# Preparing expert weights and routing one-hots in a fused mixture-of-experts, attention, mixture-of-experts kernel: which engine does what, and when

## What was changed

- In f1 ScalarE makes the high half of a weight part (1024 columns) in one pass with the scale in it, straight from the raw weights; it no longer scales them in place first.
- GpSimd scales the raw weights in place after the high halves are made (3072 columns at once for a whole expert) and then subtracts as before.
- The three ScalarE passes of an expert no longer stand behind an item in a row, but at three places inside it; those of expert 7 move from the end of the router pass into item 0, those of the shared weights into three groups of the router pass, and the six pieces from items 7 to 9 into items 8 to 10.
- All one-hots are made on VectorE, in f1 and f2. The token number is multiplied into the lane one-hots, and the tile one-hots of a chunk come from one comparison over 16 x 78 elements.
- GpSimd splits the six whole experts ahead of the first gathers; the loads of the pieces wait for the whole decoding, and one of their buffers moves.

```diff
-def scale_weights(act, raw, parts):
-    n = len(parts) * PART
-    return act.activation(raw[:, 0:n], raw[:, 0:n], ACT.Copy, scale=WS)
-def split_weights_high(act, g, base, raw, parts):
-    for n, o_hi in enumerate(parts):
-        last = act.activation(g.wf[:, base + o_hi:base + o_hi + PART], raw[:, n * PART:(n + 1) * PART], ACT.Copy)
-    return last
+def split_weight_high(act, g, base, raw, n, o_hi):
+    return act.activation(g.wf[:, base + o_hi:base + o_hi + PART], raw[:, n * PART:(n + 1) * PART], ACT.Copy, scale=WS)
+def scale_weights(pool, raw, n, parts):
+    part = raw[:, n * PART:(n + parts) * PART]
+    return pool.tensor_scalar(part, part, WS, None, ALU.mult)
...
-        piece = [w[:, 0:PART], g.late[:, 8192:8192 + PART]]
+        piece = [w[:, 3072:3072 + PART], g.late[:, 8192:8192 + PART]]
...
-            units[7 + n // 2].append(("piece", n))
+            units[8 + n // 2].append(("piece", n))
...
-                if first and n == SHARED // 2:
-                    loading.shared_high(act)
-                if first and n == SHARED - 1:
-                    split(in_turn[0])
+                if first and 0 <= n - SHARED // 2 < len(ALL_PARTS):
+                    loading.shared_high(act, n - SHARED // 2)
...
-            def item(gi, par, nxt, y_copy):
+            def item(gi, par, nxt, y_copy, weights=()):
+                between = list(weights) + [nothing] * (3 - len(weights))
                 half(gi, par, 0)
                 if nxt:
                     x_high(gi + 1, 1 - par, None if isinstance(gi, int) and gi == 0 else 2 * gi)
                 hid_high(gi, par, 0)
+                between[0]()
                 half(gi, par, 1)
+                between[1]()
                 hid_high(gi, par, 1)
+                between[2]()
                 y_copy()
...
                 for n in range(CHUNK):
                     j = c * CHUNK + n
-                    last = dve.tensor_scalar(lane_hot[c % 2][:, n], g.lanes, slot_b[:, j:j + 1], None, ALU.is_equal)
-                    if n % BY_VECTOR == 0:
-                        last = tile_one_hot(dve, c, n)
-                last.then_inc(lanes_ok, 1)
+                    dve.tensor_scalar(lane_hot[c % 2][:, n], g.lanes, slot_b[:, j:j + 1],
+                                      g.token[:, j % TILES:j % TILES + 1], ALU.is_equal, ALU.mult)
+                dve.tensor_tensor(tile_hot[c % 2], g.lanes[:, 0:SLOT_TILES].unsqueeze(1).broadcast_to((P, CHUNK, SLOT_TILES)),
+                                  slot_a[:, c * CHUNK:(c + 1) * CHUNK].unsqueeze(2).broadcast_to((P, CHUNK, SLOT_TILES)),
+                                  ALU.is_equal).then_inc(hots_ok, 1)
...
-            before_slots = 3
             if first:
                 loading.constants(nc, pool)
-                loading.shared_low(pool)
-                for u in in_turn[:before_slots]:
+                for n in range(len(ALL_PARTS)):
+                    loading.shared_low(pool, n)
+                for u in in_turn[:n_whole]:
                     split(u)
-            pool.wait_ge(slots_ok, 1)
-            for c in range(PAIRS // CHUNK):
-                if c >= 2:
-                    pool.wait_ge(inv_ok, c - 1)
-                for n in [n for n in range(CHUNK) if n % BY_VECTOR]:
-                    last = tile_one_hot(pool, c, n)
-                last.then_inc(tiles_ok, 1)
-            if first:
-                for u in in_turn[before_slots:]:
-                    split(u)
-                pool.wait_ge(split_lo, len(in_turn) + 1)
...
-            for n in range(GATHER_AHEAD):
+            pool.wait_ge(tok_ok, 1)
+            pool.wait_ge(xn_saved, 16)
+            gather(0)
+            gather(1)
+            if first:
+                for u in in_turn[n_whole:]:
+                    split(u)
+            for n in range(2, GATHER_AHEAD):
                 gather(n)
```

More of the change, by code:

```diff
@@ L43 @@
 SAVES = (SPARSE - 3) // 2
-BY_VECTOR = 4
 PART = KD * HID
@@ L49, with split_weight_low @@
     pass
-def scale_weights(act, raw, parts):
-    n = len(parts) * PART
-    return act.activation(raw[:, 0:n], raw[:, 0:n], ACT.Copy, scale=WS)
-def split_weights_high(act, g, base, raw, parts):
-    for n, o_hi in enumerate(parts):
-        last = act.activation(g.wf[:, base + o_hi:base + o_hi + PART], raw[:, n * PART:(n + 1) * PART], ACT.Copy)
-    return last
[L65 to L71, removed]
+def split_weight_high(act, g, base, raw, n, o_hi):
[3 more added lines that the diff above has]
+    return pool.tensor_scalar(part, part, WS, None, ALU.mult)
+def split_weight_low(pool, g, base, raw, n, o_hi):
+    w = base + o_hi
+    return pool.tensor_tensor(g.wf[:, w + PART:w + 2 * PART], raw[:, n * PART:(n + 1) * PART], g.wf[:, w:w + PART], ALU.subtract)
 ALL_PARTS = (O1H, O3H, O2H)
@@ L168, in router_low, with shared_high, shared_low @@
         dve.tensor_scalar(g.nws, g.nw, WS, None, ALU.mult)
-    def shared_high(self, act):
+    def shared_high(self, act, n):
         g = self.g
         act.wait_ge(self.shared_in, 48)
[L173 to L177, removed]
+        split_weight_high(act, g, NE * WEXP, staged(g, NE), n, ALL_PARTS[n]).then_inc(self.split_hi, 1)
+    def shared_low(self, pool, n):
         g = self.g
-        pool.wait_ge(self.split_hi, 1)
-        split_weights_low(pool, g, NE * WEXP, staged(g, NE), ALL_PARTS).then_inc(self.split_lo, 1)
+        pool.wait_ge(self.split_hi, n + 1)
+        scale_weights(pool, staged(g, NE), n, 1).then_inc(self.scaled, 1)
+        pool.wait_ge(self.scaled, n + 1)
+        last = split_weight_low(pool, g, NE * WEXP, staged(g, NE), n, ALL_PARTS[n])
+        if n == len(ALL_PARTS) - 1:
+            last.then_inc(self.split_lo, 1)
 def tile_statistics(g, dve, t, stat):
@@ L323, in ffn @@
         (var_ok, std, r_rows, r_t, r_xt, r_hi, r_lo, r_mm, rt, diff_ok, e_ok, member_ok, rank_ok, slots_ok,
-         lanes_ok, tiles_ok, inv_ok, tok_ok, pos_ok, xn_saved, t_done, xt_ok, up_done, tanh_ok, s_ok, hid_ok, h_hi, h_lo, dn_done, y_sh, y_sp,
+         hots_ok, inv_ok, tok_ok, pos_ok, xn_saved, t_done, xt_ok, up_done, tanh_ok, s_ok, hid_ok, h_hi, h_lo, dn_done, y_sh, y_sp,
          added) = map(sem, (
              "var_ok", "std", "r_rows", "r_t", "r_xt", "r_hi", "r_lo", "r_mm", "rt", "diff_ok", "e_ok",
-             "member_ok", "rank_ok", "slots_ok", "lanes_ok", "tiles_ok", "inv_ok", "tok_ok", "pos_ok", "xn_saved", "t_done", "xt_ok", "up_done",
+             "member_ok", "rank_ok", "slots_ok", "hots_ok", "inv_ok", "tok_ok", "pos_ok", "xn_saved", "t_done", "xt_ok", "up_done",
              "tanh_ok", "s_ok", "hid_ok", "h_hi", "h_lo", "dn_done", "y_sh", "y_sp", "added"))
@@ L362, in unit, with highs_with @@
             if kind == "expert":
-                return in_turn.index(u), n * WEXP, staged(g, n), ALL_PARTS
-            return in_turn.index(u), (KEPT - 1 - n // 3) * WEXP, piece[n % 2], ALL_PARTS[n % 3:n % 3 + 1]
+                return n * WEXP, staged(g, n), ALL_PARTS
+            return (KEPT - 1 - n // 3) * WEXP, piece[n % 2], ALL_PARTS[n % 3:n % 3 + 1]
+        def highs_with(u):
+            return len(ALL_PARTS) + sum(len(unit(v)[2]) for v in in_turn[:in_turn.index(u) + 1])
         token_f = g.late[:, 9472:9472 + SLOT_TILES]
@@ L370, in ffn @@
         items_of_round = SHARED // len(rounds)
[L372 to L377, removed]
         block = ctx.enter_context(nc.Block())
@@ L429, in tokens_of_slots @@
             def tokens_of_slots(c):
-                pe.wait_ge(lanes_ok, c + 1)
-                pe.wait_ge(tiles_ok, c + 1)
+                pe.wait_ge(hots_ok, c + 1)
                 k, per_k = c * CHUNK // TILES, TILES // CHUNK
@@ L606, in row_high, with split_high @@
                 act.activation(xn_part(n, 0), hid[par].rearrange("p (s d) -> p s d", s=2), ACT.Copy).then_inc(r_hi, 1)
-            def split(u):
-                n, base, raw, parts = unit(u)
-                if u[0] == "expert":
+            def split_high(u, n):
+                base, raw, parts = unit(u)
+                if n == 0 and u[0] == "expert":
                     act.wait_ge(g.raw_in[u[1]], 48)
@@ L617, in split @@
                         act.wait_ge(loading.split_lo, 1)
-                else:
+                elif n == 0:
                     act.wait_ge(piece_in[u[1] % 2], 48 + 16 * (u[1] // 2 + 1))
@@ L622, in split, with highs_of @@
                         act.wait_ge(split_lo, lows_with(("expert", KEPT - 1 - u[1] // 3 + 2)))
-                scale_weights(act, raw, parts).then_inc(loading.scaled, 1)
-                act.wait_ge(loading.scaled, n + 2)
-                split_weights_high(act, g, base, raw, parts).then_inc(split_hi, 1)
+                split_weight_high(act, g, base, raw, n, parts[n]).then_inc(split_hi, 1)
+            def highs_of(item):
+                return [lambda u=u, n=n: split_high(u, n) for u in units[item] for n in range(len(unit(u)[2]))] if first else []
             if first:
@@ L687, in _ @@
             for n in range(2):
```

(40 more changed lines are left out.)

## The program it belongs to

```
x = x + 0.5 * ffn(layernorm(x))        # first part, "f1"
x = x + attention(layernorm(x))        # gated linear recurrence over time
x = x + 0.5 * ffn(layernorm(x))        # second part, "f2", same weights

def ffn(x):                            # x: [4096, 256]
    shared = (silu(x @ sw1) * (x @ sw3)) @ sw2         # 256 -> 512 -> 256
    logits = x @ router_w.T + experts_bias             # 8 experts
    rw, sel = top_k(logits, 2); rw = softmax(rw)
    moe = sum over the 2 chosen experts e of
          rw_e * (silu(x @ w1[e]) * (x @ w3[e])) @ w2[e]
    return moe + shared
```

## Where the time went without the edit

| what | value |
|---|---|
| time, median of 3 runs | 1979.51 us (1978.14 to 1980.5) |
| the profiled execution | 1981.81 us, span of its trace 1980.1 us |
| busy over the span | PE 1630.3 us, DVE 1412.5, ACT 842.2, POOL 979.1 |
| 60 to 125 us | of 65 us PE busy 44.86, DVE 36.26, ACT 38.37, POOL 16.74 |
| 125 to 160 us | of 35 us PE busy 25.80, DVE 27.18, ACT 18.12, POOL 27.23; PE clock 0.88 |
| 160 to 200 us | of 40 us PE busy 14.21, DVE 19.19, ACT 10.99, POOL 26.80; PE clock 0.66 |
| 250 to 300 us | of 50 us PE busy 50.00, DVE 24.82, ACT 23.21, POOL 22.43; PE clock 1.00 |

### One profiled run, no edit

One profiled execution on the slowest core, in us unless ns is written; L12 is line 12 of the kernel. 1 busy time (PEld: TensorE's weight loads), 2 busy tenths in 40 slices (PEclk: granted clock), 3 DMA queues, 4 the chain that ended last, 5 costly groups with the idle time before them and its releaser, 6 DMA issues. The chain is left out here.

```text
span 1980.1 us, 43135 instructions
## 1 busy us (share of the span) xinstructions
PE 1630.3 (82%) x14384; PEld 1272.2 (64%) x14385; DVE 1412.5 (71%) x4238; ACT 842.2 (43%) x1554; POOL 979.1 (49%) x1341
## 2 busy tenths in 40 slices
PE   2574999999994588888888888886177899999996
PEld 2463899999983355555555555553066799999985
DVE  6565554455559579999999999999767644444567
ACT  3553544444443334444444444443162344444432
POOL 1257444445422367777777777776003545444410
PEclk9986999999996799999999999999569999999998
DMA  9600222222326189889988988899142121212135
GB/s 187 207 1 22 65 88 95 94 95 95 95 81 194 48 231 223 229 231 226 225 218 233 231 226 221 226 233 225 32 181 97 28 64 64 64 64 64 53 118 154
DMA packets 208507, 273.67 MB, mean 138 GB/s; under 512 B 78896, under 2 KB 185904, under 8 KB 204016
## 3 DMA queue, kind: packets, MB, share of 16 engines
q1 hardware_dynamic: 191744, 226.00, 43.4%
q0 software_dynamic: 16624, 45.91, 7.5%
HBM read 149.70 MB, written 122.16 MB: 137 GB/s over the span
## 5 line engine op out<-in xcount | busy, mean ns | idle before, releaser
L464 PE MATMUL psum<-work,expert_weights 128*128 128x256 f16 x5280 | 628.9, 277 | 30.5 <-DVE work L888 24.1
L464 PEld LDWEIGHTS psum<-work,expert_weights 128*128 (+1 forms) x5280 | 523.7, 100 | 103.1 <-issue 14.0
L1210 PE MATMUL psum<-gate_weights,work 128*128 128x272 f16 (+1 forms) x3840 | 483.5, 271 | 10.8 <-POOL work L1449 6.9
L1210 PEld LDWEIGHTS psum<-gate_weights,work 128*128 128x128 f16 x3840 | 315.9, 99 | 126.2 <-issue 67.7
L886 DVE SCALAR_TENSOR_TENSOR work<-work,psum 128x512 f32<-128x512 f32 x220 | 151.1, 687 | 282.6 <-ACT work L657 282.4
L479 PE MATMUL psum<-expert_weights,work 128*128 (+1 forms) x2640 | 326.6, 274 | 7.7 <-DVE work L894 7.7
L1000 POOL DMA_INDIRECT work<-token_rows,tokens_of_slots x156 | 151.8, 973 | 278.7 <-PE psum L388 250.8
L664 ACT ACTIVATE work<-work 128x512 f16<-128x512 f32 x220 | 138.5, 630 | 331.6 <-DVE work L888 331.6
L479 PEld LDWEIGHTS psum<-expert_weights,work 128*128 128x128 f16 x2640 | 254.6, 98 | 37.2 <-issue 7.0
L894 DVE TENSOR_TENSOR work<-work 128x512 f16<-128x512 f32 x220 | 159.3, 724 | 166.8 <-ACT work L664 166.8
L1358 ACT ACTIVATE expert_weights<-psum 128x544 f32<-128x544 f32 x256 | 159.8, 624 | 202.7 <-PE psum L1243 202.7
(11 more groups left out here) (166 smaller groups left out, 1649.7 us busy)
## 6 DMA issues: line engine op xcount, KB each, us to landing
gates<-expert_weights SPq DMA_DIRECT2D x128, 576.0 KB, 6.4
expert_weights<-gates SPq DMA_DIRECT2D x128, 576.0 KB, 7.3
work<-expert_outputs SPq DMA_DIRECT2D x64, 256.0 KB, 3.1
expert_weights<-in_w SPq DMA_DIRECT2D x18, 512.0 KB, 10.8
split_weights<-expert_weights SPq DMA_DIRECT2D x18, 512.0 KB, 2.7
expert_weights<-split_weights SPq DMA_DIRECT2D x1, 9216.0 KB, 36.9
token_rows<-gate_weights SPq DMA_DIRECT2D x2, 4096.0 KB, 15.1
expert_weights<-in_W_a POOLq DMA_DIRECT2D x17, 256.0 KB, 4.7
```

The lines of the kernel that those rows point to most:

```text
L464: last = pe.matmul(ps[:, h, c * ITEM:(c + 1) * ITEM], g.wf[:, bass.ds(wbase + off, P)], xt[par][:, lx, k], start=(i == 0), stop=(i == 5))
L1210: last = pe.matmul(out, left[:, l, k], right[r][:, k], start=(i == 0), stop=(i == 5))
```

## Expected

TensorE should bound the first feed-forward part's routing and weight work, but waits. The terms -25 - 5.7 - 6 + 6 + 10 + 3 - 2 gave about -20 us, so 1959 us, between 1942 and 1974.

## Measured

The edit cost 1.8% of the run time.

The changed kernel takes 2014.26 us (median of 4 runs, 2013.57 to 2016.61), the kernel before 1979.34 us (4 runs): a ratio of 1.0179, 95% interval 1.0161 to 1.0196. It is 34.9 us slower. The two profiled executions lie 31.8 us apart: 1981.81 us is above all four timed runs of the kernel before, 2013.57 us is the lowest of the changed one.

The account below looks back on a forecast made before the run.

Parts of the forecast that it names:

- The wait for expert 4 goes: First feed-forward part: one-hots off GpSimd end ScalarE's 16.65 us wait for expert 4's low halves and TensorE's 25.8 us idle, about -25 us.
- Expert 7's passes leave the place ahead of the first item: Just ahead of the first item: expert 7's passes (2.75 + 2.95 us) no longer stand there, -5.7 us.
- Spreading ScalarE's passes: Later experts: ScalarE spends 3 us in three places instead of 5.7 us in a row; waiting items gain perhaps 6 us.
- Dearer one-hots: VectorE's four chunks: a 1248-element comparison and dearer lane one-hots, less four small ones, +1.5 us each, +6 us.
- GpSimd's subtractions beside the one-hots: Nine low-half subtractions of 2.1 us now run beside VectorE's one-hots instead of while it was mostly idle, +10 us.
- Scaling on GpSimd: Pieces: scaling lengthens the chain load, high, scale, low, next load past an item's length, +3 us.
- the row of 4.58 us for an operation of 0.69 us: Profile before: an operation taking 0.69 us elsewhere took 4.58 us, read as VectorE held up while GpSimd subtracts.
- the way to the other side: Slow GpSimd scaling shuts VectorE out, six experts take over 20 us each, about 1990 us; chance of slower 0.09.
- The second part gains 2 us: Second feed-forward part: rid of GpSimd's one-hots but with more on VectorE, gains about 2 us.

## Looking back

### Why the prediction was wrong

Forecast were 1959 us (1942 to 1974), faster; measured were 2014.26 us against 1979.34, slower by 34.9 us.

**Main cause.** The GpSimd pass that scales the raw weights in place costs 47.7 us: with that pass left out and nothing else touched, the changed kernel took 1966.56 us instead of 2014.26. It costs that because VectorE's own copies, operations with a scalar and operations on two buffers in on-chip memory mostly had to wait while a GpSimd instruction ran, and VectorE was at that time the engine that the routing, and through it TensorE, waited for. VectorE's busy time fell by 45.2 us with the pass left out, nearly the 47.7 us of the whole. With the pass replaced by empty instructions, which delay GpSimd by 4.5 us an expert and touch no data, the kernel took 1966.70 us, so a GpSimd later by that much cost nothing; and in the changed kernel, up to the start of item 7, neither ScalarE nor TensorE waited for a low half. And with the pass given to ScalarE it took 1970.79 us.

The Trainium skill, page "SBUF — State Buffer", section "Who interferes with whom", says that VectorE shares one pair of read and write ports with GpSimd and that whoever has it keeps it for a whole instruction; copies and operations with a scalar in VectorE's two-port modes are among those that need it, and operations with two inputs in that memory contend with a GpSimd instruction that reads it. The trace agrees: the copy of 128 x 8 waited out a scaling (6.55 us), and the first of a chunk of lane one-hots took 7.79 us, from 166.44 us to the end of the scaling at 174.2, while a product that reads PSUM (TensorE's output buffer) took 0.67 us inside a scaling, no more than elsewhere (0.69). In one place the recorded times differ from the page: a comparison of two buffers ended 1.4 us before the scaling beside it did (last section).

```profile
85.00 7.96 POOL L59 TENSOR_SCALAR expert_weights<-expert_weights 128x3072 f32<-128x3072 f32 x1 [22.47 <-ACT expert_weights L53]
...
91.22 0.67 DVE L879 SCALAR_TENSOR_TENSOR work<-work,psum 128x512 f32<-128x512 f32 x1
...
166.44 7.79 DVE L852 TENSOR_SCALAR work<-lanes,gate_weights,token_numbers 128x128 f16<-128x128 f16 x1
```

**The steps**, each with what the forecast put on it.

- *The wait for expert 4 goes, -25 us.* It went in part: with only the one-hots moved to VectorE, TensorE's wait of 25.79 us fell to 10.60 us. Of these, 6.42 us stay even with nothing beside the chunk, 4.2 us come with the subtractions that now run there, and a wait of 4.06 us is new at an earlier place; that kernel as a whole gained 3.5 us (1976.27 us).
- *Expert 7's passes leave the place ahead of the first item, -5.7 us.* Right, nearly in full: the first item began 4.8 us earlier, and 6.3 us earlier with the scaling left out.
- *Spreading ScalarE's passes, -6 us.* With the one-hots moved and ScalarE still scaling, spreading them (with expert 7's place and the earlier gathers) took the kernel from 1976.27 to 1970.79 us, -5.5 us for what this step and the last put at -11.7: half of it.
- *Dearer one-hots, +1.5 us for each of four chunks.* Right: an undisturbed chunk takes 4.93 us (158.19 to 163.12) against 3.60 us before (141.14 to 144.74).
- *GpSimd's subtractions beside the one-hots, +10 us.* Right: without the scaling, two chunks of lane one-hots took 9.02 us instead of 3.65, together 10.7 us.
- *Scaling on GpSimd, +3 us, for the pieces alone.* This is the step that failed. The scaling of the six whole experts was priced at nothing in the sum; it cost about 40 us. Yet the row of 4.58 us for an operation of 0.69 us had been read as VectorE held up by GpSimd: the same hold was charged for the subtractions and not for the new pass. Its length was put at 6.4 us for 3072 columns, the subtraction's pace, or more, and only in the way to the other side; it is 7.95 us, 2.6 ns a column against 2.1. Up to the start of item 7 the changed kernel lies 41.0 us behind the one without scaling (217.38 against 176.37), 1.5 us of them already at the first item, behind the scaling of the shared weights.
- *The pieces.* From item 7 to item 12's up-projections the changed kernel needs 48.9 us (217.38 to 266.29), the one without scaling 42.9 us (176.37 to 219.29): 6.0 us, not 3. Here the longer chain shows in the waits: ScalarE waited 4.17 and 3.35 us for loads that start only when a low half is done, and TensorE 2.86 us for the last low half. How much of the 6.0 us is chain and how much VectorE held up was not separated.
- *The second part gains 2 us.* It lost 4.2: from its first item to its first sparse rows 95.5 us against 91.3. GpSimd is idle there (0 us busy from 1470 to 1560 us), and with only the one-hots moved it needs 95.6 us as well, so this comes with the one-hots and not with the scaling. In the rows there, TensorE's waits for GpSimd's one-hots (4.45 and 5.67 us) became waits for VectorE's (2.30 and 6.69 us), but the first chunk came 2.6 us later after the first item (64.6 us against 62.0), and the wait for the first gathered rows grew from 1.79 to 3.97 us.

The sum without the scaling was 23 us of gain; the kernel without it measured 13.2 us (1979.79 to 1966.56). So the rest taken together had the right sign and was put too large by 10 us (the second part alone had the wrong sign), and one operation that was left out of the sum for the whole experts turned the total. The way to the other side that the forecast named, slow scaling that shuts VectorE out, is what happened; it was given a chance of 0.09 and 1990 us. It was named with too short an effect: 20 us an expert was thought to make TensorE wait for the last expert, whereas TensorE waited for VectorE's routing from the end of the second item on.

From TensorE's waits by what ended them, 60 to 267 us of the changed kernel and 60 to 216 us of the one without scaling (total us, times, longest); the first fence is the changed kernel, and the rows are the one-hot products, the up-projections and the count of ranks:

```profile
PE psum L427 <- DVE gate_weights L854: 35.2, 3, 14.9
PE psum L456 <- DVE work L881: 29.3, 8, 13.6
PE psum L419 <- DVE gate_weights L794: 13.6, 1, 13.6
...
PE psum L456 <- POOL expert_weights L65: 2.9, 1, 2.9
```

```profile
PE psum L425 <- DVE gate_weights L852: 19.7, 3, 7.6
PE psum L454 <- DVE work L879: 10.3, 5, 6.4
PE psum L417 <- DVE gate_weights L792: 6.1, 1, 6.1
```

The first three rows sum to 78.1 and 36.1 us: 42.0 of the 47.7 us are waits of TensorE for VectorE. GpSimd itself is waited for once, for 2.9 us. The clock adds a little: TensorE's granted clock was 0.77 from 60 to 217 us of the changed kernel and 0.84 in the same stage (60 to 176 us) without the scaling; after each long wait a first group of 24 products takes 3.5 to 4.7 us instead of 2.78.

### What to carry to other kernels

Before you give work to GpSimd, ask what VectorE does at that time: here 73.8 us more of GpSimd's work (987.0 us busy with the scaling, 913.2 without) held VectorE up for 45.2 us, so the idle GpSimd was not a free engine. Price a moved operation on the engine it goes to by its own row, not by the nearest one, and charge it for every engine that it keeps from working. When a long wait is taken away, look for the next one in the same stretch: of 25.8 us, 10.6 us stayed as a wait for the same engine and 4.1 us came up at another place.

### What the runs showed of the hardware

- A GpSimd multiplication by a constant, 3072 float32 columns in place, took 7.95 us (2.6 ns a column), 1024 columns 2.77 us; the GpSimd subtraction of two tensors took 2.13 us for 1024 columns. One input was slower than two here, though the outputs differ too (float32 for the multiplication, float16 for the subtraction). The Trainium skill, page "GPSIMD Engine Reference", section "3. Performance versus the Vector engine", names one read port taken in turns as the floor of its two-input operations, about 2.6 cycles an element. At the 1.2 GHz which the page uses that is an estimate of 2.2 ns; the subtraction's 2.1 ns agrees nearly, and the multiplication lies above it with its single input.
- VectorE operations get in between GpSimd instructions, but few: of the sixteen lane one-hots begun at 166.44 us one had ended when the scaling did and six when the third subtraction did, at 180.6 us; the other ten took 2.3 us. Small VectorE operations suffer most for their size, since each can wait for a whole GpSimd instruction: three operations of 64 columns took 1.99, 2.04 and 2.07 us in a row beside three subtractions, instead of 0.20 to 0.22.
- Not all held operations waited to the end of the recorded scaling. A comparison of two buffers (L833) that began at 141.22 us ended at 147.56, 1.4 us before the scaling (141.01 us, 7.95 us long) did, while a copy beside another scaling waited to its end. These rows show that; why is open.

```profile
141.22 6.34 DVE L833 TENSOR_TENSOR work<-iota,gate_weights 128x312 f32<-128x312 f32 x1
147.60 0.48 DVE L835 TENSOR_REDUCE gate_weights<-work 128x39 f32<-128x312 f32 x1
148.12 0.89 DVE L836 TENSOR_SCALAR experts_of_tiles<-gate_weights 128x39 int32<-128x39 f32 x1
...
149.26 1.99 DVE L842 TENSOR_SCALAR gate_weights<-gate_weights 128x64 f32<-128x64 f32 x1
151.29 2.04 DVE L843 TENSOR_SCALAR gate_weights<-gate_weights 128x64 f32<-128x64 f32 x1
153.37 2.07 DVE L844 SCALAR_TENSOR_TENSOR gate_weights<-gate_weights 128x64 f32<-128x64 f32 x1
```
